# Reordered attention start, predictor gap and expert-tile start in a fused two-block vision transformer

## What was changed

- Attention: the first scores are issued before the value rows, the value rows are cut in parts around the second scores, and the waits of the first scores go by halves. The filler products of rounds 1 and 2 are gone. The inverse of the softmax sums is exp(-ln(sum)) on ScalarE for the first six pairs, with one VectorE product from PSUM; the last two keep VectorE's reciprocal. GpSimd no longer scales.
- GpSimd's bias steps: three before the two memsets, one after the key copies, two within the first two rounds, and the last copy in the third. Loads of the next block's weights wait for the choice of experts instead of the last scores.
- Predictor: its normalisation comes one round earlier, its first product before the last values; the first copy of expert weights is shared by VectorE and ScalarE; the one-hot row is made after it. The filler products of zeros stand in other places.
- Router: the softmax and sigmoid weights come from tanh(x/2), as exp(x) = (1+tanh(x/2))/(1-tanh(x/2)), in two steps of the shared expert's loop; the two table loads after the loop are gone. Routing steps, the table of tiles and the residual come one to three steps earlier.
- Tiles: the first rows are turned ahead of the last shared product; the splits of the last four experts' weights are done one part a tile.

The diff, cut to its core:

```diff
 HPAIRS = PAIRS // HALVES
+ON_ACT = PAIRS - 2
 HEADS, HD = 16, 16
...
 UP_SLOTS = ((0, 1), (2, 3), (5, 6))
+DVE_LOW = ((6, 0), (6, 1), (7, 0), (8, 0), (7, 1), (9, 0), (8, 1), (9, 1))
 LOAD_OF = {e: j for j, (kind, e, _) in enumerate(LOADS) if kind == "expert"}
...
+        def value_sums(o):
+            return ps[:, 6, 0:2 * CH * 2 * SEQ].rearrange("p (o c n) -> p o c n", o=2, c=CH)[:, o]
         def padding(x):
...
-            sp.wait_ge(S["score_mm"], PAIRS)
+            sp.wait_ge(S["pick_ready"], 1)
...
+            def bias_step(n):
+                part, step = divmod(n, 3)
+                later = cst[0:PARTS * EXP, CONST["later"][0] + part:CONST["later"][0] + part + 1]
+                if step == 0:
+                    ins = pool.tensor_copy(bias_parts[:, :], bias_raw)
+                elif step == 1:
+                    ins = pool.tensor_scalar(bias_off, bias_parts[:, :], later, None, ALU.mult)
+                else:
+                    ins = pool.tensor_tensor(bias_raw, bias_raw, bias_off, ALU.add)
+                ins.then_inc(S["bias_step"], 1)
+                pool.wait_ge(S["bias_step"], n + 1)
             pool.wait_ge(S["tok_mm"], HALVES)
+            pool.wait_ge(S["bias_in"], 2 * 16 * PARTS)
+            pool.wait_ge(S["const_in"], 48)
+            for n in range(3):
+                bias_step(n)
             pool.memset(vbd[:, :, :, :], 0.0).then_inc(S["pool_setup"], 1)
...
-            steps = 0
-            pool.wait_ge(S["bias_in"], 2 * 16 * PARTS)
-            pool.wait_ge(S["const_in"], 48)
-            for part in range(PARTS - 1):
-                later = cst[0:PARTS * EXP, CONST["later"][0] + part:CONST["later"][0] + part + 1]
-                for step in range(3):
-                    if step == 0:
-                        ins = pool.tensor_copy(bias_parts[:, :], bias_raw)
-                    elif step == 1:
-                        ins = pool.tensor_scalar(bias_off, bias_parts[:, :], later, None, ALU.mult)
-                    else:
-                        ins = pool.tensor_tensor(bias_raw, bias_raw, bias_off, ALU.add)
-                    ins.then_inc(S["bias_step"], 1)
-                    steps += 1
-                    pool.wait_ge(S["bias_step"], steps)
-            pool.tensor_copy(bias_parts[:, :], bias_raw).then_inc(S["bias_ready"], 1)
-            pool.tensor_copy(tri[:, :], cst2[0:RT, 0:2 * RT]).then_inc(S["tri_ready"], 1)
-            pool.tensor_copy(pad_id[:, :], const2("spare")).then_inc(S["pad_ready"], 1)
+            pool.wait_ge(S["kx_dve"], HALVES)
+            bias_step(3)
...
                                        ALU.subtract).then_inc(S["shifted"], 1)
+                if p < 2:
+                    bias_step(4 + p)
+                if p == 2:
+                    pool.tensor_copy(bias_parts[:, :], bias_raw).then_inc(S["bias_ready"], 1)
                 if p >= 3:
...
-                    pool.wait_ge(S["inverted"], d + 1)
-                    pool.tensor_tensor(attn[:, d % 2, :, :], attn[:, d % 2, :, :], rsums[:, d % 2, :, :],
-                                       ALU.mult).then_inc(S["attn_scaled"], 1)
                     pool.wait_ge(S["attn_scaled"], d + 1)
...
                         .then_inc(S["attn_added"], 1)
+            pool.tensor_copy(tri[:, :], cst2[0:RT, 0:2 * RT]).then_inc(S["tri_ready"], 1)
+            pool.tensor_copy(pad_id[:, :], const2("spare")).then_inc(S["pad_ready"], 1)
...
-            act.wait_ge(S["pool_setup"], 5)
-            for t in range(HALVES):
+            def value_blocks(t):
                 act.wait_ge(S["v_mm"], t + 1)
...
+            act.wait_ge(S["pool_setup"], 5)
+            value_blocks(0)
             def turned_probs(p):
...
+            def invert_sums(p):
+                act.wait_ge(S["pv_mm"], p + 1)
+                if p >= 2:
+                    act.wait_ge(S["attn_scaled"], p - 1)
+                link(act.activation(rsums[:, p % 2, :, :], value_sums(1), ACT.Ln))
+                act.activation(rsums[:, p % 2, :, :], rsums[:, p % 2, :, :], ACT.Exp, scale=-1.0).then_inc(S["inverted"], 1)
             for p in range(PAIRS + 2):
...
                     turned_probs(p - 2)
+                if p == 1:
+                    value_blocks(1)
+                if p == PAIRS:
+                    square(1, 0)
+                if p == PAIRS + 1:
+                    inverse_root(1, 0)
+                if 3 <= p < ON_ACT + 3:
+                    invert_sums(p - 3)
                 if p < PAIRS:
...
             predictor_exp(0)
+            act.wait_ge(S["pick_ready"], 1)
+            act.wait_ge(S["pv_mm"], PAIRS)
+            act.wait_ge(S["w1a_in"], 16)
+            e = act.value_load(pick[1:2, 0, 0:1], min_val=0, max_val=EXP - 1)
+            act.activation(w1s[:, 0, 1, :], w1a[:, bass.ds(e, 1), 1, :], ACT.Copy).then_inc(S["w1_second"], 1)
             square(1, 1)
...
                 act.wait_ge(S["routed"], DONE["top", t])
-                act.activation(rex[:, t, :, :], rtok[:, t, :, :], ACT.Exp).then_inc(S["r_exp"], 1)
+                act.activation(rex[:, t, :, :], rtok[:, t, :, :], ACT.Tanh, scale=0.5).then_inc(S["r_exp"], 1)
...
-                if n == 4:
+                if n == 3:
                     token_rows(1)
+                if n == 5:
+                    residual_rows(0)
                 if n == 6:
-                    residual_rows(0)
+                    route_exp(0)
+                    route_exp(1)
                 if n == 8:
...
-            act.preload_act_table_set("natural_log_exp_and_others")
-            route_exp(0)
-            route_exp(1)
-            act.preload_act_table_set("silu_and_others")
...
                     weigh(t - 2)
-                if t in split_after:
-                    split_weights(LOAD_OF[split_after[t]], 0)
-                    split_weights(LOAD_OF[split_after[t]], 1)
+                if t < 2 * (BLOCKS - 7):
+                    split_weights(7 + t // 2, t % 2)
...
-            def invert_sums(p):
-                dve.wait_ge(S["pv_mm"], p + 1)
+            def scale_values(p):
+                if p < ON_ACT:
+                    dve.wait_ge(S["inverted"], p + 1)
                 if p >= 2:
                     dve.wait_ge(S["attn_added"], p - 1)
-                bank = ps[:, 6, 0:2 * CH * 2 * SEQ].rearrange("p (o c n) -> p o c n", o=2, c=CH)
-                dve.tensor_copy(attn[:, p % 2, :, :], bank[:, 0])
-                dve.reciprocal(rsums[:, p % 2, :, :], bank[:, 1]).then_inc(S["inverted"], 1)
+                if p >= ON_ACT:
+                    dve.wait_ge(S["pv_mm"], p + 1)
+                    link(dve.reciprocal(rsums[:, p % 2, :, :], value_sums(1)))
+                dve.tensor_tensor(attn[:, p % 2, :, :], value_sums(0), rsums[:, p % 2, :, :], ALU.mult)\
+                   .then_inc(S["attn_scaled"], 1)
...
                     scores_max(p)
-                if p == PAIRS:
-                    centre(1, 0, h)
-                if p == PAIRS + 2:
+                if p == 0:
+                    dve.wait_ge(S["pool_setup"], 5)
+                if p < HALVES:
+                    value_blocks(p)
+                if p == PAIRS + 1:
                     scale(1, 0, xn)
                 if p >= 3:
-                    invert_sums(p - 3)
+                    scale_values(p - 3)
+                if p == PAIRS - 1:
+                    centre(1, 0, h)
...
                 e = dve.value_load(pick[r:r + 1, p // HPAIRS, 0:1], min_val=0, max_val=EXP - 1)
-                dve.tensor_copy(w1s[:, p % 2, :, :], w1a[:, bass.ds(e, 1), :, :]).then_inc(S["w1_copied"], 1)
+                part = slice(0, 1 if p == 0 else CH)
+                dve.tensor_copy(w1s[:, p % 2, part, :], w1a[:, bass.ds(e, 1), part, :]).then_inc(S["w1_copied"], 1)
             first_matrix(0)
+            one_hot(0)
             centre(1, 1, h)
...
                     predictor_pick(1)
+                    one_hot(1)
                 if p + 1 < PAIRS:
...
                 dve.wait_ge(S["r_exp"], HALVES)
+                less = sel.rearrange("p t k c e -> p (t k c e)")[:, 0:HALVES * RC * (ROUTE + 1)]                    .rearrange("p (t c e) -> p t c e", t=HALVES, c=RC)
+                dve.tensor_scalar(less[:, :, :, :], rex[:, :, :, :], -1.0, 1.0, ALU.mult, ALU.add)
+                link(dve.tensor_scalar(rtok[:, :, :, :], rex[:, :, :, :], 1.0, None, ALU.add))
+                dve.tensor_scalar(swt[:, :].rearrange("p (t c) -> p t c", t=HALVES), less[:, :, :, EXP], 0.5, None, ALU.mult)
+                link(dve.reciprocal(less[:, :, :, 0:EXP], less[:, :, :, 0:EXP]))
+                link(dve.reciprocal(less[:, :, :, ROUTE], less[:, :, :, ROUTE]))
+                link(dve.tensor_tensor(rex[:, :, :, 0:EXP], rtok[:, :, :, 0:EXP], less[:, :, :, 0:EXP], ALU.mult))
+                link(dve.tensor_tensor(rex[:, :, :, ROUTE], rtok[:, :, :, ROUTE], less[:, :, :, ROUTE], ALU.mult))
                 link(dve.tensor_reduce(rsum[:, :, :], rex[:, :, :, 0:EXP], AX.X, ALU.add))
```

(127 more changed lines are left out.)

## The program it belongs to

```python
h = patches @ W_proj.T + b_proj + pos_emb                    # 576 x 256
# causal attention, 16 heads of 16, linear bias by distance
k, q, v = split(norm(h) @ W_kqv.T)
h = h + softmax(q @ k.T / sqrt(256) + bias, causal) @ v
# one expert of 8 for each image, chosen from its last token ("the predictor")
x = norm(h); last = x[:, -1, :]
sel = argmax(softmax(gelu(last @ Wp1 + bp1) @ Wp2 + bp2))
h = h + x + 0.3 * ((gelu(x @ W1[sel] + b1[sel]) @ W2[sel] + b2[sel]) @ Wo + bo)
# linear attention and a dense feed-forward network, with residuals
h = block1(h)
# mixture of experts: 2 of 8 experts for each token, and a shared expert
x = norm(h)
w = softmax(x @ gate.T); top 2, renormalised
h = h + sum_k w_k * expert_k(x) + sigmoid(x @ g) * shared(x)
```

## Baseline

| what | before |
|---|---|
| time, median of 3 runs | 317.21 us |
| the profiled execution: its own time | 319.8 us |
| its span | 317.9 us |
| TensorE busy | 287.8 us (91%) |
| VectorE busy | 205.9 us (65%) |
| ScalarE busy | 159.5 us (50%) |
| GpSimd busy | 130.3 us (41%) |
| TensorE's share of the chain that ended last | 67% |
| VectorE's share of it | 15% |

### One profiled run, no edit

The page is one execution under the profiler, slowest core; times in us unless marked ns, Lnnn a source line. Parts: engine busy times, 40 slices in busy tenths (PEclk is TensorE's granted clock), DMA queues, the critical chain, the costliest instruction groups (busy, mean ns, idle before and its releaser), DMA issues.

```text
span 317.9 us, 6589 instructions
## 1 busy us (share of the span) xinstructions
PE 287.8 (91%) x2339; PEld 231.4 (73%) x2339; DVE 205.9 (65%) x465; ACT 159.5 (50%) x303; POOL 130.3 (41%) x133
## 2 busy tenths in 40 slices
PE   8989989978899999988997999999998799999990
PEld 5868846754344466655665988889998799999890
DVE  0657989865854223989885797668557696544336
ACT  2546725561684354334415584566796394444400
POOL 7099646649930002000000069967569144222320
PEclk9999999999999999999799999999999799999997
DMA  7999200399994003700003000084249322211044
GB/s 240 420 425 439 109 0 6 123 384 283 279 158 6 1 2 113 309 2 0 0 3 140 2 0 2 0 341 144 62 133 329 122 66 68 92 60 35 33 144 131
DMA packets 24030, 41.39 MB, mean 130 GB/s; under 512 B 8032, under 2 KB 17864, under 8 KB 23488
## 3 DMA queue, kind: packets, MB, share of 16 engines
q1 hardware_dynamic: 15328, 34.11, 31.6%
q10 hardware_dynamic: 7024, 3.37, 5.7%
q0 software_dynamic: 1648, 3.50, 3.4%
HBM read 30.78 MB, written 10.19 MB: 129 GB/s over the span
## 4 chain that ended last, share of the span: by engine, by line
PE 67%; DVE 15%; ACT 7%; issue 4%; DMA 4%; SPq 1%; POOL 1%; ACTq 0%; DVEq 0%; POOLq 0%
PE ps L1634 10%; PE ps L1635 9%; PE ps L1636 9%; PE ps L1851 5%; PE ps L1822 4%; PE ps L1614 4%; PE ps L1628 3%; PE ps L1620 3%; PE ps L1689 2%; PE ps L1721 2%; PE ps L1710 2%; DMA X<-patches 2%; PE ps L1676 2%; PE ps L2219 2%; DVE acc L1599 1%
## 5 line engine op out<-in xcount | busy, mean ns | idle before, releaser
L642 POOL TENSOR_TENSOR wslot<-wraw,wslot 128x352 fp32r<-128x352 f32 (+1 forms) x34 | 35.0, 1030 | 4.7 <-DVE table L1503 2.2
L684 POOL DMA_INDIRECT yd<-yrow,xrow x16 | 18.0, 1122 | 39.5 <-ACT yrow L1008 39.5
L658 POOL CAST rows<-cst 96x6 uint32<-96x6 f32 x2 | 0.3, 190 | 60.3 <-DVE xlo L1063 60.3
L1634 PE MATMUL ps<-wslot,xT_hi 128*128 x64 | 22.7, 355 | 0.0
L1635 PE MATMUL ps<-wslot,xT_lo 128*128 x64 | 21.3, 333 | 0.0
L1636 PE MATMUL ps<-wslot,xT_hi 128*128 x64 | 21.2, 331 | 0.0
L866 ACT ACTIVATE wslot<-wraw 128x1408 fp32r<-128x1408 f32 (+1 forms) x19 | 20.9, 1120 | 0.4 <-issue 0.4
L1566 DVE TENSOR_TENSOR hp<-sil_t,ps 128x352 f32<-128x352 f32 x16 | 8.3, 519 | 15.6 <-PE ps L1636 14.8
L698 ACT ACTIVATE sq<-xc 128x576 f32<-128x576 f32 x10 | 6.8, 683 | 20.9 <-DVE xc L1041 20.9
L1822 PE MATMUL ps<-w1a,xn 128*64 x32 | 15.4, 603 | 0.8 <-DVE w1s L1194 0.8
L1634 PE MATMUL ps<-xhi,wslot 128*128 128x288 f32 (+1 forms) x48 | 15.4, 321 | 0.7 <-DVE hraw L1537 0.7
(11 more groups left out here) (290 smaller groups left out, 967.0 us busy)
## 6 DMA issues: line engine op xcount, KB each, us to landing
xd<-pad SPq DMA_DIRECT2D x1, 6144.0 KB, 36.7
wraw<-moe_gu SPq DMA_DIRECT2D x7, 704.0 KB, 5.8
w1a<-w1x SPq DMA_DIRECT2D x1, 4096.0 KB, 17.0
w2a<-w2x SPq DMA_DIRECT2D x1, 4096.0 KB, 24.9
wraw<-moe_down SPq DMA_DIRECT2D x6, 384.0 KB, 5.6
wraw<-moe_gu ACTq DMA_DIRECT2D x3, 704.0 KB, 4.4
xrow<-xd SPq DMA_DIRECT2D x16, 128.5 KB, 2.1
fw<-ffn_w SPq DMA_DIRECT2D x2, 1024.0 KB, 9.3
```

Source lines behind the costliest of these rows:

```text
L642: pool.tensor_tensor(lo[:, piece], raw[:, piece], hi[:, piece].bitcast(F32), ALU.subtract)\
L684: pool.indirect_dma_start(yd, bass.IndirectOffsetOnAxis(xrow[t % ROW_SLOTS][:, EMB:EMB + 1].bitcast(U32), 0), yrow[:, t % 2, :], None).the ...
L1634: pe.matmul(bank, whi, xh, start=first, stop=False)
```

## Timing with the edit

Run time went down by 1.1%.

The changed kernel takes 314.13 us in the median of 12 runs (312.73 to 315.96), against 317.27 us for the kernel before in 12 runs (315.62 to 320.32). The ratio is 0.989, with a 95% interval of 0.986 to 0.992: faster by 3.1 us. The profiled executions differ by more, 319.8 against 314.23 us, in part because TensorE was granted less clock in the one of before: 0.983 in the mean against 0.994.

The account below looks back on a forecast made before the run. The prediction took the kernel to be bound by TensorE's order in the three stretches touched, almost always busy but starting each late. Terms 1.9 + 1.5 + 2.3 - 0.4 = 5.3 us took 317.2 to 311.9 us, range 309.3 to 315.0 us.

Parts of the forecast that it names:

- the start of attention: Attention's start: first scores before the value rows, half 0 of the keys ready near 32 us, not 35.8; net 1.9 us.
- the predictor: Around the predictor: one-hot off the chain, first copy halved, later transfers sparing a contended copy; gain 1.5 us.
- the tiles: Start of the tiles: earlier turning of rows and a split cut in pieces recover 2.3 us of 2.9 us waits.
- The collision: Start of attention: the moved bias steps collide with the first normalisation, costing about 1 us.
- this part of the forecast, 1.2 us: After the choice of experts: the first expert product starts 1.2 us sooner beyond the first gain.
- the choice of experts hardly moves by itself: Predictor: normalisation one round earlier, but VectorE also has the last two reciprocals, so the choice hardly moves; no size given.
- later transfers spare a contended copy: After the predictor: later transfers spare a contended copy; no separate size, part of the 1.5 us gain.
- stalls: Tighter routing order: stalls from it were expected to take off 0.4 us.
- the inserted router arithmetic falls under 6 us of shared products: Before the tiles: the inserted router arithmetic would run beneath 6 us of TensorE's shared products.
- The strongest way to the other side: Bias steps stretch normalisation over 3 us; weight loads and splits, 14 us later, hold expert rounds: about 319 us; slower 0.05.

## Looking back

### Why the prediction was right on the time, and where its steps missed

The forecast was 311.9 us in a range of 309.3 to 315.0 us; measured were 314.13 us. The direction was right and the gain was 3.1 us instead of 5.3. One step was too small and two were wrong. That the time still falls inside the range is in part luck: the start of attention brought more than forecast and made up for part of what the predictor and the tiles did not bring.

**The main cause is the start of attention.** With only the order of scores and value rows and the bias steps changed, the kernel of before takes 314.77 us, 2.7 us less; with only these two undone, the changed kernel takes 316.94 us, 2.8 us more (2.4 us by the ratios to the kernel before). The first scores start at 31.2 us instead of 38.8 us, as the eight key copies of the first half take 2.3 us instead of 7.1 us and the scores no longer stand behind 7.3 us of value rows. Their maximum, subtraction and exponential run while TensorE makes value rows. The prediction had this mechanism and sized it at 1.9 us net, 2.9 us less 1 us for bias steps that collide with the first normalisation. The failed step is the size of this term: in the two profiles the lead at the last scores is 3.75 us, 0.68 us of it there before the change acts, so about 3.1 us net. The collision is there, but costs 0.2 us and not 1 us (from the first subtraction of the normalisation to the first key copy 9.59 us instead of 9.36 us): the two normalising products take 2.10 us together instead of 0.76 us each, but the low parts that follow take 1.43 us instead of 2.05, with the memsets and no longer the bias steps beside them.

**Both halves of the start are needed.** With the bias steps alone put back in the changed kernel, the key copies take 6.4 us instead of 2.3, TensorE waits 4.0 us for them and the kernel takes 321.1 us. With the order alone put back it takes 320.0 us, since the bias steps then stand between the first subtractions where nothing hides them, and TensorE waits 2.0 us. Each is over the kernel before. Part of that is the clock: around each of these waits the granted clock fell from 1.00 to 0.50 (until 40.2 us, and from 48.7 to 52.0 us), and it did not fall there with both undone. In the first of the two it cost 2.4 us: from the first scores to the second 8.8 us instead of 6.35 us.

The Trainium skill has a rule on the stretched key copies, in "SBUF — State Buffer", section "Who interferes with whom": VectorE and GpSimd share a port pair, and when a VectorE instruction runs in a mode that uses both port pairs, whichever of the two engines issues first holds the shared pair for its whole instruction, while the other is blocked. The traces agree in part. With the bias steps put back, the longest key copy took 1.96 us beside a GpSimd addition of 1.80 us that started with it, and copies stayed at 0.37 us where GpSimd was idle; but beside a GpSimd multiplication of 2.42 us three of five copies kept their 0.36 us, so that instruction did not block VectorE for its whole length. The same section says that a VectorE instruction with two inputs in SBUF does not collide with a GpSimd instruction that only writes; the low parts beside the memsets, 1.43 us for two, agree.

**The predictor was forecast to bring 1.5 us, and the lead shrank there.** The one-hot did leave the chain and the copy was halved. From the choice of experts to the first expert product the kernel takes 2.06 us instead of 3.63 us, so this part of the forecast, 1.2 us, was even exceeded. But from the last scores to the first expert product it takes 18.34 us, against 18.43 us before: the choice itself ends 16.28 us behind the last scores instead of 14.80 us. The first failed step is then that "the choice of experts hardly moves by itself". The normalisation, brought one round earlier, makes the predictor's hidden layer ready only 0.2 us sooner (11.86 us behind the last scores instead of 12.07), and its second product then starts 2.2 us behind it instead of 0.1 us: ahead of it in TensorE's order stand the last values product, which waits for a scaling that a reciprocal of 1.05 us holds up on VectorE, and 1.1 us of filler products. With the start of attention put back in the changed kernel the same distances come out (11.86, 16.28 and 18.34 us), and with the start alone changed the choice ends 14.66 us behind the last scores; so it is the predictor's edits that did this.

The second failed step is the sentence that later transfers spare a contended copy. GpSimd's weight splits moved on from 70.8 to 77.0 us at the start and from 90.1 to 98.5 us at the end. The expert rounds took 37.24 us up to the last up product instead of 35.56, and 1.7 us of the lead went. The splits met two residual sums on VectorE, which took 3.21 instead of 0.94 us, and the weight copy of the fifth round, which took 2.48 instead of 0.70 us. The sums alone do not account for the loss: they are stretched alike in all five profiles in which the loads come late, but the rounds took 37.2 to 37.3 us in the three where that copy was stretched too, and 35.7 and 36.0 us in the two where the splits missed it. So 1.7 us is the price in this execution, and it was 0.2 to 0.4 us in those two. Issuing the loads early again is no cure: the kernel then took 316.65 us, and the copies and the normalisation of the first rounds were stretched instead (2.37 and 2.29 us).

**The start of the tiles was forecast to bring 2.3 us, less 0.4 us for stalls.** The mechanism was there: from the first tile product to the turning of the fourth tile's rows the stretch fell from 6.55 to 4.84 us (1.7 us), and the shared up products from 27.63 to 26.86 us. The failed step is that "the inserted router arithmetic falls under 6 us of shared products". It takes 4.8 us, from 229.44 to 234.24 us, stretched by GpSimd's weight splits that run beside it from 226.4 us; it stands ahead of the last product of the shared expert, and ScalarE, whose queue runs in order, passes the delay on to the first tile: behind that product stand the issue of four loads and a weight split of 2.11 us, and only then the token rows' high part, which starts at 238.68 us. From the last shared up product to the first tile product the kernel took 10.49 us instead of 8.24. Net, the whole stretch gained 0.2 us. With the arithmetic alone moved one step later, the changed kernel took 312.0 us in the median of 4 runs, and that stretch 8.68 us; the stretch is what shows the cause, as the intervals of the two times overlap.

**The strongest way to the other side** was named as a normalisation stretched by over 3 us and late splits that hold up the expert rounds. The first did not come; the second did, at 1.7 us in the profiled execution and not enough to turn the result.

The two profiled executions show more than the medians: at the last product the lead is 5.7 us. Of it, 0.7 us was there before the change acts, and I estimate about 3.3 us as granted clock of these two executions alone. The clock was 0.94 from 130 to 159 us before and 0.97 from 250 to 293 us, against 1.00 for the same work after; from the queries to the shared expert the kernel took 1.6 us more before, and from the fourth tile's rows to the last product 1.7 us more.

### What to carry to other kernels

When a stage begins with a long latency chain over several engines, give TensorE the chain's first input and then the bulk work, and clear the helper engine's side work from beside whatever makes that first input: here, with the rest of the change in place, either alone left the kernel slower than it was before, and both together made it 2.7 us faster. Work put "in the shadow" of TensorE is only free if nothing ahead of the shadow's end waits behind it in the queues of the other engines: follow the delayed result through each in-order queue, not only to TensorE. And moving GpSimd's bulk work on VectorE's account moves the collision; it has to be laid where VectorE isn't on the chain. When an experiment makes TensorE wait, read its granted clock behind the wait before the whole cost is put down to the wait.

### What the runs showed of the hardware

Small VectorE instructions are held up beside GpSimd too, though not every one: in the router arithmetic, beside GpSimd's weight splits, 96 partitions by 6 elements took 1.01 us and 0.86 us, while a reciprocal of the same size between them took 0.19 us. A stretched weight copy grew by more, from 0.70 to 2.48 us. Around waits of 4.0 and 2.0 us in attention TensorE's granted clock fell from 1.00 to 0.50 for a stretch, and eight score products took 2.19 us instead of 1.19 us. And the inverse of 128x144 sums took 1.06 us as a reciprocal on VectorE, but 0.29 and 0.32 us as logarithm and exponential on ScalarE; that freed VectorE, though with the start of attention alone changed, and the reciprocals kept, the last scores started as early (53.90 us against 53.74 us).
